# Causal attention with each head on a quarter of TensorE's rows: one stack of keys, and the mask as a matmul of its own

**Trace summary.** How to read it: one execution, slowest core, us unless ns; L and a number is a source line. 1 busy time by engine, 2 the same in 40 slices (tenths; PEclk the granted TensorE clock), 3 DMA queues, 4 the chain that set the end, 5 groups by cost and what they waited for, 6 DMA issues and landing times. The chain is left out here.

```text
span 896.8 us, 14440 instructions
## 1 busy us (share of the span) xinstructions
PE 750.9 (84%) x4894; PEld 455.1 (51%) x4894; DVE 596.0 (66%) x1110; ACT 464.0 (52%) x800; POOL 263.3 (29%) x350
## 2 busy tenths in 40 slices
PE   8479699999999999999979963788519976899694
PEld 7246343444444444444444342677417865778573
DVE  7456888899999999999968511447304534675375
ACT  4221277777777787777737730246105634563121
POOL 6200013233222222333311167000760052412560
PEclk9777699999999999999999777769858987999898
DMA  6756014655544454345300059114424554653241
GB/s 195 186 112 203 18 33 94 181 164 159 143 132 137 146 154 151 86 128 130 104 1 28 26 159 357 39 32 127 159 105 130 165 163 132 200 177 118 78 123 34
DMA packets 78891, 112.30 MB, mean 125 GB/s; under 512 B 15780, under 2 KB 59620, under 8 KB 76708
## 3 DMA queue, kind: packets, MB, share of 16 engines
q1 hardware_dynamic: 68884, 81.67, 32.5%
q0 software_dynamic: 9280, 29.11, 9.6%
q10 hardware_dynamic: 656, 0.59, 0.4%
HBM read 59.92 MB, written 50.99 MB: 124 GB/s over the span
## 5 line engine op out<-in xcount | busy, mean ns | idle before, releaser
L823 ACT ACTIVATE probs<-psum 128x1024 f32<-128x1024 f32 (+3 forms) x384 | 290.2, 816 | 134.0 <-PE psum L1000 131.7
L1156 DVE TENSOR_REDUCE max_parts<-psum 128x8 f32<-128x1024 f32 (+2 forms) x192 | 235.1, 1224 | 63.8 <-PE psum L974 60.2
L1014 PE MATMUL psum<-probs,v_aug 128*32 128x512 f32 (+3 forms) x1536 | 169.9, 515 | 4.9 <-POOL probs L693 4.3
L1000 PE MATMUL psum<-qs,ks 64*128 64x512 f32 (+3 forms) x768 | 159.1, 414 | 3.3 <-ACT probs L823 3.1
L693 POOL TENSOR_SCALAR_AFFINE_SELECT probs<-probs 128x512 f32<-128x512 f32 x128 | 82.3, 643 | 266.2 <-ACT probs L823 266.2
L1000 PEld LDWEIGHTS psum<-qs,ks 64*128 64x128 f32 x768 | 74.0, 190 | 130.8 <-ACT probs L823 114.2
L1163 DVE TENSOR_REDUCE max_parts<-psum 128x1 f32<-128x512 f32 x192 | 130.7, 681 | 0.0
L974 PE MATMUL psum<-km,qs 64*128 64x128 f32 (+2 forms) x704 | 94.1, 339 | 36.0 <-DMA km<-k_parts 21.5
L1513 PE MATMUL psum<-w_all,v_aug 128*128 x376 | 106.5, 409 | 2.9 <-ACT v_aug L1378 2.6
L974 PEld LDWEIGHTS psum<-km,qs 64*128 64x128 f32 x704 | 58.5, 193 | 60.4 <-issue 23.4
L1386 ACT ACTIVATE v_aug<-psum 128x128 f32<-128x128 f32 x94 | 26.1, 277 | 116.3 <-PE psum L1513 61.0
(11 more groups left out here) (172 smaller groups left out, 853.2 us busy)
## 6 DMA issues: line engine op xcount, KB each, us to landing
v_aug<-x_sorted SPq DMA_DIRECT2D x94, 128.0 KB
y_sorted<-v_aug SPq DMA_DIRECT2D x94, 128.0 KB
km<-k_parts SPq DMA_DIRECT2D x62, 160.0 KB
x_sorted<-g_rows POOLq DMA_DIRECT2D x6, 1536.0 KB, 9.7
y_sums<-g_sign SPq DMA_DIRECT2D x32, 256.0 KB, 4.9
qs<-q_parts SPq DMA_DIRECT2D x62, 128.0 KB
ks<-k_parts SPq DMA_DIRECT2D x64, 64.0 KB
w_all<-in_L_ffn_we_dram SPq DMA_DIRECT2D x16, 256.0 KB
```

Of the source, the lines that this page charges most:

```text
L823: act.activation(probs[s % (LAG + 1)][:, 2 * hh:2 * hh + 2, off:TT], psum[:, 2 * hh:2 * hh + 2, off:TT], ACT.Exp, scale=SCALE).then_inc(p_ ...
L1000: last = pe.matmul(bank[2 * hh + hp][:, off:TT], ks[buf][rows, c * P:(c + 1) * P], qs[buf][rows, hh, half * TT + off:(half + 1) * TT], sta ...
L1014: last = pe.matmul(bank[sum_bank][32 * h:32 * h + 32, off:TT], v_aug[:, group, c, :], probs[s % (LAG + 1)][:, h, off:TT], start=(c == 0), ...
L1156: dve.tensor_reduce(out=max_parts[:, :, h0:h1, slice(*tiles), slot], in_=psum[:, wide_bank:wide_bank + 2, :].rearrange("p a (s w) -> p (a ...
```

**Old kernel.**

| What | Before |
|---|---|
| Median of three runs | 902.33 us |
| The profiled execution's own time, and its span | 898.54 us, 896.8 us |
| TensorE matmul busy in the span | 750.9 us (84%) |
| VectorE busy | 596.0 us (66%) |
| ScalarE busy | 464.0 us (52%) |
| Idle time of TensorE before the maxima's matmuls (L974), put down to the load of `km` | 21.5 us |

**Computes.**

```python
q = (x @ wq).reshape(bsz, seqlen, NH, HD).transpose(0, 2, 1, 3)     # NH = 32, HD = 8
k = (x @ wk).reshape(bsz, seqlen, NKV, HD).transpose(0, 2, 1, 3)    # NKV = 8
v = (x @ wv).reshape(bsz, seqlen, NKV, HD).transpose(0, 2, 1, 3)
...
att = jnp.einsum('bhqd,bhkd->bhqk', q, k) / math.sqrt(HD)
att = jnp.where(mask[None, None, :, :], -jnp.inf, att)              # causal
att = jax.nn.softmax(att, axis=-1)
y = jnp.einsum('bhqk,bhkd->bhqd', att, v)
...
x = x + ga * (y @ wo)
...
x = x + gb * ffn(h)    # 16 experts, 4 for each token, and one shared expert
```

**Modification.** Each head gets 32 rows of the array. Its stack has three products of 8 rows (high by high, high by low, low by high; the product of the low parts goes) and the two rows of the maximum. `km` goes: the maxima and the scores read the same `ks`, the maxima only its 24 product rows. The marks of the mask leave the stacks: on a diagonal unit, a further matmul of `before` by `marks` adds to the block in PSUM. Heads of a unit are now always the two of one half, and halves alternate so that neighbouring units in TensorE's order have other quarters. In a step the order is: one half of the scores, wide, the product, the other half, narrow. Instead of `km`'s fills, GpSimd prepares only the two small mark tiles, and the loads of each group are eight of 24 rows.

```diff
-PROD = 4 * HD
+RG = P // REP
+PROD = 3 * HD
 STACK = PROD + 2
...
+FORMS = [(P, (0, 8, 2), 0, True), (2 * P, (2, 7, 4), 2, False), (2 * P, (1, 6, 4), 0, True),
+         (4 * P, (3, 4, 1), 0, True), (4 * P, (4, 5, 1), 1, False), (4 * P, (7, 8, 1), 0, True)]
+WIDE = [(*form, hh) for form in FORMS for hh in (1, 0)]
...
-NARROW = [(hp, hh, i) for i in (5, 6, 7) for hh in range(2) for hp in range(2)]
+NARROW = [(hh, hp, i) for i in (5, 6, 7) for hp in range(2) for hh in range(2)]
...
+        def load_stacks(eng, group, heads):
             buf = group % NBUF
+            for h in heads:
+                rows = slice(RG * h, RG * h + PROD)
+                eng.dma_start(qs[buf][rows].bitcast(F32), q_dram[h % DC, group, :, h // DC, :]).then_inc(stack_in[buf], 16)
+                eng.dma_start(ks[buf][rows].bitcast(F32), k_dram[group]).then_inc(stack_in[buf], 16)
...
+        def heads(group, s, k):
+            units = pairs(group, s)
+            return (1 - WIDE[units[0] % NPAIR][-1] if len(units) else 0) ^ k
...
-                km_marks(0)
                 pool.memset(v_aug[:], 1.0).then_inc(v_ones, 1)
-                km_marks(1)
-                km_marks(2)
...
                 def wide(n):
...
+                    for k, i in enumerate(tiles):
+                        at = (i + 1) * P - w if diagonal else i // 4 * TT if w < TT else 0
                         for hp in range(2):
-                            rows = slice(64 * hp, 64 * hp + 64)
+                            h = 2 * hh + hp
+                            rows = slice(RG * h, RG * h + PROD)
+                            last = pe.matmul(bank[wide_bank + hp][:, k * w:(k + 1) * w], qs[buf][rows, i * P:(i + 1) * P],
+                                             ks[buf][rows, at:at + w], start=(k == 0),
+                                             stop=(k == len(tiles) - 1 and not diagonal), skip_group_check=True)
+                    if diagonal:
+                        for hp in range(2):
+                            h = 2 * hh + hp
+                            rows = slice(RG * h, RG * (h + 1))
+                            ends = bank[wide_bank + hp].rearrange("p (k w) -> p k w", w=w)[:, :, w - P:w]
+                            last = pe.matmul(ends, before[rows, :], marks[rows, 0:len(tiles), :], start=False, stop=True,
                                              skip_group_check=True)
                     last.then_inc(wide_full, 1)
...
                         scores(group, s, 0)
                         for n in units[0:1]:
                             wide(n)
-                        scores(group, s, 1)
-                        for n in units[0:1]:
-                            narrow(n)
                         if s >= LAG:
                             product(group, s - LAG)
                         elif group:
                             product(group - 1, s - LAG + NSTEP)
+                        scores(group, s, 1)
+                        for n in units[0:1]:
+                            narrow(n)
```

More of the change, by code:

```diff
@@ L45 @@
 LEAST = -3.0e38
-PROD = 4 * HD
+RG = P // REP
+PROD = 3 * HD
 STACK = PROD + 2
 SPAN, BEFORE, STEP, LATER = 4, 50, 33, 27
-assert SPAN * (P // 2 - PROD) == P
+assert SPAN * RG == P and STACK <= RG
 STEPS = [(0, c, c * P) for c in range(TC // 2)] + [(1, c, max(0, c - TC // 2) * P) for c in range(TC)]
 NSTEP = len(STEPS)
[L62 to L67, removed]
-NARROW = [(hp, hh, i) for i in (5, 6, 7) for hh in range(2) for hp in range(2)]
+FORMS = [(P, (0, 8, 2), 0, True), (2 * P, (2, 7, 4), 2, False), (2 * P, (1, 6, 4), 0, True),
+         (4 * P, (3, 4, 1), 0, True), (4 * P, (4, 5, 1), 1, False), (4 * P, (7, 8, 1), 0, True)]
+WIDE = [(*form, hh) for form in FORMS for hh in (1, 0)]
+NARROW = [(hh, hp, i) for i in (5, 6, 7) for hp in range(2) for hh in range(2)]
 NPAIR = len(WIDE)
@@ L296, in block_kernel @@
         h_t = sb(whole, "h_t", [P, 2, DC, TT], F32)
-        KY, KX, KU, KM = 0, T, 2 * T, 2 * T + TT
-        qs, km = [None] * NBUF, [None] * NBUF
+        KM = DC * T + TT
+        hx = [sb(whole, f"hx{k}", [P, KM], F32R) for k in range(2)]
+        hy = [sb(whole, f"hy{k}", [P, DC, T], F32R) for k in range(2)]
         probs = [sb(whole, "probs0", [P, REP, TT], F32)]
-        for stack, k in ((whole, 0), (whole, 2), (attn, 1)):
-            qs[k] = sb(stack, f"qs{k}", [P, REP // 2, T], F32R)
-            km[k] = sb(stack, f"km{k}", [P, KM], F32R)
+        qs = [sb(attn, f"qs{k}", [P, T], F32R) for k in range(NBUF)]
         ks = [sb(attn, f"ks{k}", [P, T], F32R) for k in range(NBUF)]
[L310 to L314, removed]
-        l_sb = sb(attn, "l_sb", [P, T // 4], F32)
[L316 to L321, removed]
+        h2_hi = [hx[0][:, 0:DC * T].rearrange("p (c t) -> p c t", c=DC), hy[0]]
+        h2_lo = [hx[1][:, 0:DC * T].rearrange("p (c t) -> p c t", c=DC), hy[1]]
+        before = sb(attn, "before", [P, P], F32R)
+        marks = sb(attn, "marks", [P, TJ, P], F32R)
+        ones_at = h_t[:, 0, 0, 0:1]
+        l_sb = sb(attn, "l_sb", [P, T // 4], F32)
+        drawn = l_sb[:].rearrange("p (a k) -> p a k", a=2)
+        q_dram = nc.dram_tensor("q_parts", (DC, GROUPS, 3 * HD, REP // DC, T), F32, kind="Internal").ap()
+        k_dram = nc.dram_tensor("k_parts", (GROUPS, PROD, T), F32, kind="Internal").ap()
+        PASS_OUT = 16 * (3 * DC + 3)
         wq_sb = sb(pro, "wq_sb", [P, DC, NH * HD], F32)
@@ L352, in block_kernel @@
         x_s = [sem(f"x_loaded_{k}") for k in range(2 * B)]
-        ident_s, before_s, marks_s, kmark_s = sem("ident_ready"), sem("before_ready"), sem("marks_ready"), sem("km_marked")
-        ones_s, q_marked, v_ones, parts_set = sem("ks_ones"), sem("qs_marked"), sem("v_ones"), sem("max_parts_set")
+        ident_s, marks_s = sem("ident_ready"), sem("marks_ready")
+        ones_s, v_ones, parts_set = sem("ks_ones"), sem("v_ones"), sem("max_parts_set")
         c_silu, c_repd, gates_read, gate_mm, gate_made = sem("c_silu"), sem("c_repeated"), sem("gates_read"), sem("gate_mm"), sem("gate_made")
@@ L362, in block_kernel @@
         stack_in = [sem(f"stacks_loaded_{k}") for k in range(NBUF)]
-        ks_in = [sem(f"ks_loaded_{k}") for k in range(NBUF)]
-        FIRST_LOADS, LOADS, KS_LOADS = 16 * 8, 16 * 10, 16 * 4
+        LOADS = 16 * 2 * REP
         MODCOLS = [1, 0, 4, 3]
@@ L535, in qk_parts_out @@
                     sp.wait_ge(lo_done, QKV * (n - 1) + 1)
-                    for to, at, width in K_OUT[half]:
-                        sp.dma_start(k_dram[b * NKV * HD:(b + 1) * NKV * HD, :, to:to + width],
-                                     k_parts[:, half, :, at:at + width]).then_inc(qk_out[n - 1], 16)
+                    for a, part in enumerate((0, 0, 1)):
+                        sp.dma_start(k_dram[gs, a * HD:(a + 1) * HD, toks], k_parts[:, half, part, :]).then_inc(qk_out[n - 1], 16)
                     for m in range(DC):
                         sp.wait_ge(lo_done, QKV * (n - 1) + m + 2)
-                        for part in range(2):
-                            sp.dma_start(q_dram[m, gs, :, part, :, toks], q_parts[half][:, part, m, :].bitcast(F32))\
+                        for a, part in enumerate((0, 1, 0)):
+                            sp.dma_start(q_dram[m, gs, a * HD:(a + 1) * HD, :, toks], q_parts[half][:, part, m, :].bitcast(F32))\
                               .then_inc(qk_out[n - 1], 16)
@@ L547, in _ @@
                 for half in range(2):
-                    sp.wait_ge(qk_out[half], PASS_OUT[half])
+                    sp.wait_ge(qk_out[half], PASS_OUT)
                 for group in range(NBUF):
[L550 to L556, removed]
                     sp.wait_ge(ones_s, group + 1)
-                    for hp in range(2):
-                        load_keys(sp, group, hp, ks, T, ks_in)
+                    load_stacks(sp, group, range(REP) if group else range(2))
+                    if group == 0:
+                        sp.wait_ge(stack_in[0], LOADS)
                 qk_parts_out(3)
@@ L570, in rows_in @@
                     sp.wait_ge(row_out, 64 * (group + 1))
[L571 to L575, removed]
+                    for h in range(REP):
+                        at = RG * h + PROD
+                        sp.dma_start(qs[buf][at:at + 2].bitcast(F32),
+                                     m_dram[group, :, h * TC:(h + 1) * TC].rearrange("s x b q -> s (x b q)"))\
                           .then_inc(row_in[buf], 16)
@@ L587, in _ @@
                             for half in range(2):
[L588 to L591, removed]
+                                sp.wait_ge(qk_out[2 + half], PASS_OUT)
+                        load_stacks(sp, group + 2, range(REP))
                     if group < NS:
@@ L628, in _ @@
                                    pattern=[[-1, P]], channel_multiplier=1).then_inc(ident_s, 1)
[L629 to L635, removed]
+                chain = Chain(pool, marks_s, 0)
@@ L636, in _ @@
+                chain.link(pool.memset(drawn[:], 0.0))
```

(121 more changed lines are left out.)

**Estimate beforehand.** The prediction took TensorE to set attention's pace, VectorE close behind and the next limit. Some 13 us from attention and 3 us from the prologue gave 902 - 16 = 886 us, with a range of 866 to 900 us.

**Effect.** The edit cost 11.2% of the run time.

The changed kernel takes 1000.56 us (median of ten runs, 989.73 to 1009.87) against 898.22 us for the kernel before in the same runs (889.86 to 904.82): a ratio of 1.112, with a 95% interval of 1.107 to 1.117. It is 102 us slower. (The ratio leaves out three of the changed kernel's ten runs, of 1007 to 1010 us, which count as slow.)

What follows compares the result with a forecast made beforehand.

Steps and rivals of the forecast that it cites:

- With heads on quarters TensorE would need about 1.65 us a step: Attention: fills on different rows run together, shrinking from 0.93 to about 0.5 us, so TensorE's step falls from 1.99 us.
- VectorE's 1.91 us a step: Attention: VectorE's unchanged 1.226 + 0.681 us; its 7.9% idle share caps the gain at 31 us, 13 us expected.
- the new place of the product: Attention step: it hands ScalarE its halves more evenly but delays narrow; no gain or loss was put down.
- Fewer bytes and no fills of the keys' tile: Prologue: a shorter wait for the first loads, saving some 3 us.
- The way to end slower: Attention: VectorE waits for narrow behind the product, idle gaps lower TensorE's clock; 0.1 us a step, about 920 us; slower 0.11.

**Why the prediction was wrong.**

The forecast was 886 us, in a range of 866 to 900; the changed kernel takes 1000.56 us against 898.22 us before, a ratio of 1.112 (1.107 to 1.117).

A step of attention fills PSUM four times: two halves of the *scores*, and for VectorE's maxima a *wide* unit of two banks and a *narrow* one of one bank. The *product* with the values is TensorE's longest piece of a step.

**The main cause is TensorE's clock.** In the middle of attention its granted clock fell from 1.00 to 0.65: with levels of 0.50 and 1.00, a mean of 0.65 means about 70% of the time at 1.2 instead of 2.4 GHz. At 1.2 GHz TensorE sets the pace again; a product with the values went from 1.06 to 1.94 us. A step went from 2.04 to 2.56 us on average, which over 192 steps is 100 of the 102 us.

**What lowered the clock** are two parts of the change together: the fills use 24 or 26 rows of each quarter of 32, and the product stands between the two halves of the scores, where before it stood behind all four fills.

| Form | Time | Clock in 300 to 400 us | us a step, 200 to 400 us |
|---|---|---|---|
| before | 898.22 | 1.00 | 2.04 |
| as changed | 1000.56 | 0.65 | 2.56 |
| changed, old order of a step | 983.71 | 0.70 | 2.44 |
| changed, all 32 rows of a quarter in use | 995.85 | 0.72 | 2.53 |
| changed, both | 907.51 | 0.98 | 2.00 |
| before, 34 of 64 rows in use | 1122.44 | 0.50 | 3.33 |
| before, new order of a step | 933.28 | 0.97 | 2.25 |

Undoing either part gives back 17 us at most; undoing both gives back 93 us. That rows count by themselves is shown on the kernel before: when only the rows that its fills read were cut from 64 to 34 of each half, with the same instructions, columns and order (the mask of the maxima is left out with them), the clock fell to 0.50 and the time rose to 1122.44 us. That the order counts beside them is shown by the changed kernel with all rows in use, which takes 995.85 us in the new order and 907.51 us in the old one, at clocks of 0.72 and 0.98. How the order acts on the clock is not shown: in the kernel before it left the clock at 0.97.

Point by point:

- *With heads on quarters TensorE would need about 1.65 us a step and stop being the limit.* This is the step that failed. Fills on different quarters do run together, and at full clock they took 0.67 us in front of a product in the step that was read, not 0.93 (0.5 to 0.6 had been forecast). But the sum held the clock at 1.00, which the trace had shown for the old form only. In the new form the mean was 0.65; at the lower level the product alone takes 1.94 us, and TensorE, busy for all of the stretches at 0.50 that were read, stayed the limit.
- *VectorE's 1.91 us a step is the next limit; at most 31 us can come from it, and 13 us were expected.* As a limit this held. With the clock restored, by all rows in use and the old order, a step took 2.00 us against 2.04 in 200 to 400 us, and VectorE was busy for 92.9 of 100 us against 92.1. The 13 us were not there, though: 0.04 us in each of 192 steps would be 8 us, which is within what counts of 98 and 100 units can tell, and attention as a whole took 431.5 us in that form against 425.5 us before. In the changed kernel itself, steps at full clock took 2.03 us.
- *Nothing was put down for the new place of the product.* Wrong. In the kernel before, that move alone cost 34 us (933.28 against 899.06 us) at a clock of 0.97: narrow stands behind the product of up to 1.06 us, VectorE waits for it, and TensorE idles for 6.7 of 100 us.
- *Fewer bytes and no fills of the keys' tile would save some 3 us of the prologue.* They did not: the first scores began at 103.0 us instead of 101.2.
- *The way to end slower* named both right things, a wait for narrow behind the product and a lower clock, but priced them at 0.1 us a step, and gave slower a chance of 0.11. It was 0.52 us a step. It also blamed idle gaps, and the clock fell with TensorE busy for 98 of 100 us.

My first explanation after the result fell too. I held that fills that run together leave TensorE too little time streaming. With neighbouring units put on the same quarters, so that they follow one another, the changed kernel took 1161.15 us at a clock of 0.50. With two full-height products added to each step it took 1357.37 us, again at 0.50, with TensorE busy for 100 of 100 us; operands without zeros gave 1357.54 us.

The Trainium skill's page "TensorE: Matmul & The Clock Gate", section "What's actually happening", says that the clock gate is set by how busy TensorE has been recently. The run at 100 of 100 us busy and 0.50 does not agree with that, if busy is what the profile counts; the measurement decides. The Trainium skill's page "Trainium Kernel Development and Optimization", section "Performance Expectations", calls matmul busy time a bad measure of how close a kernel is to its roofline, since matmuls are pipelined; the traces here agree, with 97.94 and 97.95 of 100 us busy for steps of 2.04 and 2.56 us.

What stays open: why full-height work added to each step did not bring the clock back, how the order of a step acts on the clock, and the 9 us between the form with all rows in use and the old order (907.51 us) and the kernel before, which are no more than the runs of one kernel differ. In the traces the first scores begin 5 us later (106.3 against 101.2 us), and the clock was 0.84 in 400 to 500 us, where the kernel before had 0.96.

**What to carry to other kernels.**

Before you make a TensorE-bound loop lighter by using fewer of the array's rows, ask which engine will hold the pace then, and whether TensorE keeps its clock at that pace: a mean clock of 0.65 cost 100 us here where 31 us were the most to be had. Rows that hold zeros made a matmul no longer here (512 columns at full clock took 0.50 us with 24 rows and with 32), and they can keep the clock up: with the old order, using the idle rows took the kernel from 983.71 to 907.51 us. Read the granted clock beside the busy share, since the busy share showed nothing (97.94 and 97.95 of 100 us), and test an order of issue apart from a layout.

**What the runs showed of the hardware.**

- Fewer rows in use went with a lower granted clock: 34 rows in place of 64, with instructions, columns and order unchanged, gave 0.50 in place of 1.00 (1122.44 against 897.21 us), and 32 rows in place of 24 or 26 of each quarter, in the old order, 0.98 in place of 0.70, though the added rows hold zeros on one side.
- TensorE can be busy for 100 of 100 us at half clock and stay there: a form with two products of 128 rows added to each step ran at 0.50 from 120 to 700 us, the same with zeros as with data in them (1357.37 and 1357.54 us).
- Two causes that each looked small when undone alone (17 and 5 us, the latter within the spread of the runs) were worth 93 us when both were undone: the effects of parts did not add up.
